# Stores of x0 on ScalarE's DMA queue, ids in two transfers, and xh read from eight copies in DRAM

### What does this kernel compute?

```python
e = stack([tbl_f[ids[:, f]] for f in range(39)], axis=1)        # [2048, 39, 16]
x0 = xk = e
for idx, (W, b) in enumerate(layers):                           # W: [39, fk, 128]
    z = einsum('bhd,bkd,hks->bsd', x0, xk, W) + b[None, :, None]
    z = relu(z)
    if idx != 2:
        xk = z[:, :64, :]
        direct.append(z[:, 64:, :])
    else:
        direct.append(z)
z = concatenate(direct, axis=1).sum(-1)                         # [2048, 256]
h = concatenate([z, dense_ctx], axis=1)
h = maximum(h @ W_top1 + b_top1, 0)
h = maximum(h @ W_top2 + b_top2, 0)
y = h @ W_top3
```

### What does the change do?

The stores move to ScalarE's queue and program, spread over the groups of two chunks earlier. The first 5 of the 80 columns of ids travel alone, and the weights on ScalarE's queue are issued after they have landed. A second DRAM tensor, `x0_rep`, gets eight copies of each of two half sets of fields (two DRAM-to-DRAM transfers a chunk on ScalarE's queue, 320 KB together), and a part of `xh` is read in one transfer of 128 partitions, eight partitions from each of 16 rows, where it was two transfers of 64 partitions, each from one row.

```diff
+COPIES = 8
+        x0_rep = nc.dram_tensor("x0_rep", (CHUNKS * 2 * COPIES * PARTS * GT * W,), F32, kind="Internal")
-        s_ids = sem("ids_loaded")
+        s_ids = [sem(f"ids_loaded{i}") for i in range(2)]
+        s_rep = [sem(f"x0_copied{i}") for i in range(2)]
+        def rep_at(c, second):
+            return (2 * c + second) * COPIES * PARTS * GT * W
+
         def xh_loads(c):
-            return 2 * 16 * (c // AHEAD + 1)
+            return 16 * (c // AHEAD + 1)
 
         @block.sync
-            sp.dma_start(ids_sb[:], ids).then_inc(s_ids, 16)
-            def store_x0(c):
...
+            for i, some in enumerate((slice(0, LOOKUPS), slice(LOOKUPS, N_LOOKUPS))):
+                sp.dma_start(ids_sb[:, :, some], ids[:, :, some]).then_inc(s_ids[i], 16)
             def load_xh(c, part):
                 slot = xh_slot(c, part)
-                for lo, field in ((0, 2 * part), (HALF, 2 * part + 1)):
-                    sp.dma_start(xh[lo:lo + HALF, slot],
-                                 bass.AP(x0_rows, x0_at(c, field * GT), [[0, HALF], [1, GT * W]])
-                                 ).then_inc(s_xh[slot], 16)
-            store_x0(0)
+                sp.dma_start(xh[:, slot], bass.AP(x0_rep, rep_at(c, 0) + part * GT * W,
+                                                  [[PARTS * GT * W, 2 * COPIES], [0, HALF // COPIES], [1, GT * W]])
+                             ).then_inc(s_xh[slot], 16)
+            def wait_copied(c):
+                sp.wait_ge(s_rep[c % 2], 16 * 2 * (c // 2 + 1))
             load_pair0(0)
+            wait_copied(0)
             for part in range(PARTS):
                 load_xh(0, part)
-            store_x0(1)
             load_pair0(1)
+            wait_copied(1)
...
-            store_x0(2)
-            store_x0(3)
...
             for c in range(3, CHUNKS):
                 load_pair0(c)
-                if c + 1 < CHUNKS:
-                    store_x0(c + 1)
+                wait_copied(c)
 
         @block.gpsimd
-            pool.wait_ge(s_ids, 16)
-            pool.tensor_tensor(rows_sb[:], ids_sb[:, 0, :], ids_sb[:, 1, :], ALU.add).then_inc(s_rows, 1)
-            pool.wait_ge(s_rows, 1)
+            for i, some in enumerate((slice(0, LOOKUPS), slice(LOOKUPS, N_LOOKUPS))):
+                pool.wait_ge(s_ids[i], 16)
+                pool.tensor_tensor(rows_sb[:, some], ids_sb[:, 0, some], ids_sb[:, 1, some], ALU.add).then_inc(s_rows, 1)
+                pool.wait_ge(s_rows, i + 1)
+                for n in range(some.start, min(some.stop, GATHER_FIRST * LOOKUPS)):
+                    look_up(n)
 
         @block.scalar
+            act.wait_ge(s_ids[0], 16)
             act.dma_start(w0_sb[0:ROWS0], w0_fwd).then_inc(s_w0, 16)
...
+            def store_x0(c):
+                act.wait_ge(s_gather[c], 16 * LOOKUPS)
+                full, used = LOOKUPS - 1, RW * lookups(c)[-1][1]
+                for field, n0, n1, rows in ((0, 0, full, P), (0, full, LOOKUPS, used), (FIELDS, 0, AGAIN, P)):
+                    act.dma_start(bass.AP(x0_rows, x0_at(c, field) + n0 * P * D, [[D, rows], [P * D, n1 - n0], [1, D]]),
+                                 emb[0:rows, LOOKUP0[c] + n0:LOOKUP0[c] + n1, :]).then_inc(s_x0[c % 2], 16)
+
+            def copy_rows(c):
+                act.wait_ge(s_x0[c % 2], 16 * 3 * (c // 2 + 1))
+                if c >= 2:
+                    act.wait_ge(s_rep[c % 2], 16 * 2 * (c // 2))
+                for second in range(2):
+                    act.dma_start(bass.AP(x0_rep, rep_at(c, second), [[PARTS * GT * W, COPIES], [GT * W, PARTS], [1, GT * W]]),
+                                  bass.AP(x0_rows, x0_at(c, second * GT), [[0, COPIES], [2 * GT * W, PARTS], [1, GT * W]])
+                                  ).then_inc(s_rep[c % 2], 16)
+
+            store_x0(0)
+            copy_rows(0)
             copy_x0(0)
+            store_x0(1)
+            copy_rows(1)
             for n, g in enumerate(GROUPS):
...
                 for c in range(CHUNKS):
                     if c and n == first_of(0, c) - 3:
                         copy_x0(c)
+                    if c > 1 and n == first_of(0, c - 2) + 3:
+                        store_x0(c)
+                    if c > 1 and n == first_of(0, c - 2) + 6:
+                        copy_rows(c)
```

More of the change, by code:

```diff
@@ L295, in load_xh @@
                 slot = xh_slot(c, part)
-                for lo, field in ((0, 2 * part), (HALF, 2 * part + 1)):
-                    sp.dma_start(xh[lo:lo + HALF, slot],
-                                 bass.AP(x0_rows, x0_at(c, field * GT), [[0, HALF], [1, GT * W]])
-                                 ).then_inc(s_xh[slot], 16)
-            store_x0(0)
+                sp.dma_start(xh[:, slot], bass.AP(x0_rep, rep_at(c, 0) + part * GT * W,
[3 more added lines that the diff above has]
+                sp.wait_ge(s_rep[c % 2], 16 * 2 * (c // 2 + 1))
             load_pair0(0)
+            wait_copied(0)
             for part in range(PARTS):
                 load_xh(0, part)
-            store_x0(1)
             load_pair0(1)
+            wait_copied(1)
             for part in range(PARTS):
                 load_xh(1, part)
-            store_x0(2)
-            store_x0(3)
             sp.wait_ge(s_wlow, PIECES)
             load_pair0(2)
+            wait_copied(2)
             for part in range(PARTS):
@@ L336, in look_up @@
                                         ).then_inc(s_gather[at // LOOKUPS], 16)
-            pool.wait_ge(s_ids, 16)
-            pool.tensor_tensor(rows_sb[:], ids_sb[:, 0, :], ids_sb[:, 1, :], ALU.add).then_inc(s_rows, 1)
-            pool.wait_ge(s_rows, 1)
+            for i, some in enumerate((slice(0, LOOKUPS), slice(LOOKUPS, N_LOOKUPS))):
[4 more added lines that the diff above has]
+                    look_up(n)
             at = GATHER_FIRST * LOOKUPS
-            for n in range(at):
-                look_up(n)
             for s in range(len(SUBS)):
```

### What did one profiled run look like?

One profiled execution on the slowest core, in us unless ns is written; L12 is line 12 of the kernel. 1 busy time (PEld: TensorE's weight loads), 2 busy tenths in 40 slices (PEclk: granted clock), 3 DMA queues, 4 the chain that ended last, 5 costly groups with the idle time before them and its releaser, 6 DMA issues.

```text
span 371.5 us, 5453 instructions; the slowest of 8 cores (365.5 to 371.5 us)
## 1 busy us (share of the span) xinstructions
PE 326.4 (88%) x1884; PEld 295.0 (79%) x1884; DVE 231.2 (62%) x198; ACT 154.6 (42%) x266; POOL 275.8 (74%) x213
## 2 busy tenths in 40 slices
PE   0065754979799999999999999999999999999997
PEld 0044543868699999999999999999999999999985
DVE  0402624186586868686868686868686886868510
ACT  1200313235272727272726263636363635454313
POOL 2874551539689898989898989898989693939630
PEclk9996796899899999999999999999999999999999
DMA  7679699699999999999899999898989899800000
GB/s 202 192 125 210 95 198 183 128 229 234 230 199 224 190 226 184 235 204 227 170 219 176 218 187 220 176 218 178 222 172 222 177 225 198 189 1 2 1 2 0
DMA packets 36562, 63.99 MB, mean 172 GB/s; under 512 B 21771, under 2 KB 25580, under 8 KB 36406
## 3 DMA queue, kind: packets, MB, share of 16 engines
q1 hardware_dynamic: 33106, 59.49, 75.5%
q10 hardware_dynamic: 868, 3.48, 3.0%
q0 software_dynamic: 2560, 0.66, 2.4%
HBM read 62.58 MB, written 1.03 MB: 171 GB/s over the span
## 4 chain that ended last, share of the span: by engine, by line
PE 73%; DMA 14%; SPq 9%; issue 1%; POOL 1%; DVE 0%; ACT 0%
PE z L526 15%; PE z L516 11%; PE z_odd L526 9%; PE z L533 8%; PE z_even L526 8%; DMA x_rows<-emb 7%; PE z_odd L533 5%; PE z_even L533 4%; PE z L545 4%; DMA pair<-x_rows 4%; SPq L297 4%; PE z_odd L545 2%; PE z_even L545 2%; SPq L286 2%; SPq L289 2%; DMA ids_sb<-in_ids_dram 2%
## 5 line engine op out<-in xcount | busy, mean ns | idle before, releaser
L350 POOL TENSOR_TENSOR low<-prod,high 128x768 fp32r<-128x768 f32 (+1 forms) x128 | 197.0, 1559 | 59.5 <-ACT high L418 58.6
L418 ACT ACTIVATE high<-prod 128x768 fp32r<-128x768 f32 (+1 forms) x128 | 91.0, 735 | 94.1 <-DVE prod L477 89.0
L477 DVE TENSOR_TENSOR prod<-xh,xk 128x1280 f32<-128x1280 f32 x64 | 92.0, 1482 | 34.2 <-ACT xk L371 28.0
L334 POOL DMA_INDIRECT emb<-in_table_dram,rows_sb x80 | 78.2, 977 | 14.8 <-issue 11.6
L526 PE MATMUL z<-prod,w_whole 128*128 128x256 f32 x320 | 81.6, 386 | 8.4 <-ACT direct L371 5.8
L516 PE MATMUL z<-prod,w_sb 117*128 117x256 f32 (+1 forms) x224 | 59.6, 411 | 13.6 <-DVE prod L477 7.7
L526 PEld LDWEIGHTS z<-prod,w_whole 128*128 128x128 f32 x320 | 56.9, 193 | 14.8 <-ACT direct L371 6.0
L477 DVE TENSOR_TENSOR prod<-pair,x_ps 117x1024 f32<-117x1024 f32 (+1 forms) x32 | 34.2, 1084 | 53.3 <-DMA pair<-x_rows 26.8
L516 PEld LDWEIGHTS z<-prod,w_sb 117*128 117x128 f32 (+1 forms) x224 | 44.0, 207 | 20.1 <-issue 14.5
L477 DVE TENSOR_TENSOR prod<-xh,xk_odd 128x1280 f32<-128x1280 f32 x32 | 46.3, 1483 | 14.7 <-POOL low L350 7.4
L533 PE MATMUL z<-high,w_high 128*128 128x256 f32 x160 | 53.9, 362 | 1.1 <-ACT high L418 1.1
(11 more groups left out here) (63 smaller groups left out, 290.4 us busy)
## 6 DMA issues: line engine op xcount, KB each, us to landing
xh<-x_rows SPq DMA_DIRECT2D x128, 320.0 KB
pair<-x_rows SPq DMA_DIRECT2D x48, 273.0 KB
x_three<-x_rows SPq DMA_DIRECT2D x48, 39.0 KB
xh<-in_w_dram ACTq DMA_DIRECT2D x2, 640.0 KB, 9.8
w_whole<-in_w_dram ACTq DMA_DIRECT2D x1, 1280.0 KB
emb<-in_table_dram,rows_sb POOLq DMA_INDIRECT x80, 8.2
wt_sb<-in_W_top_dram SPq DMA_DIRECT2D x2, 512.0 KB
x_rows<-emb SPq DMA_DIRECT2D x16, 32.0 KB
```

Source lines behind the costliest of these rows:

```text
L334: pool.indirect_dma_start(emb[:, at, :], None, table, bass.IndirectOffsetOnAxis(ap=rows_sb[:, at:at + 1], axis=0)).then_inc(s_gather[at // ...
L350: pool.tensor_tensor(low_sub(s), prod_sub(s), high_sub(s).bitcast(F32), ALU.subtract).then_inc(s_low, 1)
L418: act.activation(high_sub(s), prod_sub(s), ACT.Copy).then_inc(s_high, 1)
L477: dve.tensor_tensor(prod_tiles(n), one, other.unsqueeze(1).broadcast_to([rows, many, W]), ALU.mult).then_inc(s_prod, 1)
```

### How fast was the old version?

| | |
|---|---|
| time, median of 3 runs | 374.42 us (371.43 to 424.53) |
| profiled execution, its own time / span of its slowest core | 373.29 us / 371.5 us |
| PE, PEld busy | 326.4 us (88%), 295.0 us (79%) |
| POOL, DVE, ACT busy | 275.8 us (74%), 231.2 us (62%), 154.6 us (42%) |
| DMA moved | 63.99 MB, mean 172 GB/s over the span |
| SyncE's queue (q1) / ScalarE's (q10) | 59.49 MB, 75.5% of 16 engines / 3.48 MB, 3.0% |
| xh<-x_rows | 128 issues of 320 KB (8 a chunk) |
| pair<-x_rows, x_three<-x_rows | 48 of 273 KB, 48 of 39 KB (3 of each a chunk) |
| x_rows<-emb | 16 each of 32, 24 and 7 KB |

### Did it help?

Run time went up by 15.2%.

The changed kernel takes 429.12 us (427.56 to 433.19), against 373.76 us for the kernel before beside it: a ratio of 1.152 (95% interval 1.143 to 1.162). It is 55 us slower; 365 us had been forecast, in a range of 354 to 375. One of the four runs of the kernel before was in a slower state that a program on all 8 cores sometimes shows (424.53 us); it is in the median and not in the ratio.

What follows compares the result with a forecast made beforehand. The prediction took the DMA queue to bound the kernel until about 119 us, then TensorE. Closing 17 us of gaps, less 6 us for copies and 1 to 2 us, gave some 9 us: 374.4 - 9 = 365 us, range 354 to 375.

Steps and rivals of the forecast that it cites:

- pair1 can follow xh0 without a gap: SyncE's queue, 20 to 97 us: with stores moved out, pair loads directly follow the previous chunk's xh loads; 17 us are gaps.
- the forecast's sum: Without copies: the 9 us put on the stores' move, less 6 us for copies not made, up to 15 us gain.
- the idea in the forecast: Start of the kernel: stores out of SyncE's queue let pair loads go earlier; pair3 lands some 9 us earlier, about 88 us.
- The copies as traffic: DMA until pair3 lands: the copies add 0.33 MB a chunk, 1.3 MB or 6 us in that stretch.
- No faster xh from 16 rows: xh reads: no faster read expected from the copies, as xh already fills the engines; if quicker instead, about 355 us.
- The way to the slower side: DMA to the end: copies cost read and write, 20.3 us a chunk, about 384 us; chance of slower 0.12.
- The ids: Kernel start: the earlier first ids (5.91 us before) gain little, as the weights now start after them.

### Why was the prediction wrong?

**The main cause, left out of the sum.** ScalarE makes the high parts of the products, which TensorE and GpSimd need for every group of layers 1 and 2. The change puts a wait for the landed store into ScalarE's program ahead of the copies. The forecast counted the copies' bytes and never asked who stands still for them: it put this wait at nothing. With that wait taken away and all bytes kept, the kernel took 386.5 us instead of 429.1: 43 of the 55 us lost. With the wait alone put into a kernel without copies, 386.2 became 412.5 us; there ScalarE waited 97 us for landings ahead of its splits. Of the 43 us, then, 26 are shown for the wait alone. The other 17 arise with the copies behind it and were not isolated by a run; the chain of the changed kernel lies for 14 us on ScalarE issuing the two copies once the wait has ended. With the stores in longer runs, wait and copies together cost as much, 44 us (411.9 against 367.7). Part of the loss is clock: after a stop TensorE worked at a granted 0.50, then 0.70; what that costs was not separated.

**The step that failed in what was summed: "pair1 can follow xh0 without a gap"**, that is, that without a store in SyncE's queue the pair loads of a chunk go out right behind the `xh` loads of the chunk before. It took for granted that a store lands soon once no load stands before it in its queue. It did not. With the stores moved, no copies and no wait on ScalarE, the stores of chunks 1 to 3 were under way for 17.3, 16.7 and 18.9 us, later ones for up to 23, where a store behind eight loads in one queue had taken 13.6. Pair loads wait for the store: those of chunks 1 and 2 went out 1 to 2 us later than before, those of chunk 3 14 us later. VectorE waited 98 us for pair loads (before, 27), and that kernel took 386.2 us against 374.6. Without copies the forecast's sum was a gain of up to 15 us; measured was a loss of 12. The forecast also left out that a store in ScalarE's program stands behind that engine's work on the chunk two before: from one store to the next but one the chain took 39.75 us, 22.95 of them the landing, for two chunks, which had taken 37.4 at TensorE's pace before. A store placed earlier in that program was not tried, so how the 12 us divide between landing and place stays open.

The store's form is a part of what makes it slow. As 256 runs of 192 and 320 bytes instead of 1,008 of 64 it landed in 11 to 13 us, and the kernel without copies then took 367.7 us, below the kernel before (0.974 to 0.988 of it). So the idea in the forecast holds where the store is quick: pair3 landed 5 us earlier than before (91.9 us against 96.9), and the time fell by 7 us, half of the 15. An estimate by turns, one run of the store on a DMA engine to one 5 KB run of the `xh` loads (5,120 bytes at a sixteenth of the 212 GB/s that the kernel before moved from 80 to 200 us are 0.39 us), gives 24 us for the 63 runs that each of 16 engines has and 6 us for 16; measured were 17 to 23 and 11 to 13. Turns may be part of it, then, and are not all; the rest stays open. The Trainium skill, "DMA: Bandwidth & Descriptors", section "Issuing engines are not separate DMA queues", says that transfers started by different engines run on the same 16 DMA engines and interleave, and that a second issuer saves only issue time. The kernel with the stores moved agrees, 17.3 us on a queue of its own against 13.6 us in line. The Trainium skill, same page, section "Queues, rings and completion order", says that the semaphore of a transfer is written only after every earlier write of that DMA engine, across its queues. That would keep a store late whatever its form, and as the landings fell by a third with longer runs it can at most be the part left open.

**The copies as traffic: 6 us in the forecast, nothing measured.** With and without copies, and nobody waiting for the store, 386.5 and 386.2 us. **No faster xh from 16 rows:** no gain shows between those two either, but in both VectorE waited for pair and not for `xh`, so the speed of the read itself was not tested (VectorE's waits: 98 and 86 us for pair, about 1 for `xh`).

**The way to the slower side** that was named, copies that cost read and write and make DMA set the pace, 384 us, is not what happened. In 200 to 330 us DMA was busier before (0.91) than after (0.84): the transfers waited too.

**The ids** were judged rightly: with the split of the ids alone the kernel before took 1.000 of its time (0.997 to 1.004). The ids came 3.7 us earlier, and the last of the first gathers took 8.1 instead of 4.6 us.

### What carries over to other kernels?

A wait for a DMA's landing, put into the program of an engine that also computes, is paid by all who need that engine (here 26 us by itself): look for its landing time under load, not for its bytes. Issuing dependent transfers from an engine that has nothing else to do, or further behind the store, is the remedy to try; no run here tried it. A second queue took a small transfer out of a line, but not out of the way of the loads: before moving it, lengthen its contiguous runs (386.2 us became 367.7), and ask what stands ahead of it in the new engine's program.

### What did the runs show of the hardware that was not expected?

- A store of 63 KB in runs of 64 bytes, alone on its queue, took 17 to 19 us beside full loads on another queue, and later up to 23 us; the first store, before any of these loads was issued, took 2.3 to 3.3 us. 64 KB in runs of 192 and 320 bytes took 11 to 13 us beside the first full loads.
- 0.33 MB more a chunk, copied from DRAM to DRAM, showed no cost (386.5 us against 386.2) in a kernel whose DMA engines were 0.92 busy from 100 to 330 us without the copies and 0.94 with them.
- The fifth gather on GpSimd's queue took 8.1 us where the DMA engines' share was 0.94 to 0.97, and 4.6 us where it was issued 4 us later, at shares of 0.65 and 0.39: both landed at 17 us.
